# First attention: where the layer norm of a finished sequence is computed

**Trace summary.** How to read it: one execution, slowest core, us unless ns; L and a number is a source line. 1 busy time by engine, 2 the same in 40 slices (tenths; PEclk the granted TensorE clock), 3 DMA queues, 4 the chain that set the end, 5 groups by cost and what they waited for, 6 DMA issues and landing times.

```text
span 923.3 us, 13827 instructions
## 1 busy us (share of the span) xinstructions
PE 851.6 (92%) x4836; PEld 702.1 (76%) x4836; DVE 625.2 (68%) x970; ACT 449.6 (49%) x1196; POOL 279.1 (30%) x214
## 2 busy tenths in 40 slices
PE   4688989897899999899999889999999999999986
PEld 4467767675678888788888678888888888888765
DVE  6778888888585456654456857575766666767795
ACT  3698989897322333333247334343434333333433
POOL 1354545355020000000036343333333333333332
PEclk9899999998999999999999989999999999999998
DMA  8000000000123332332330201102030202010002
GB/s 288 24 23 2 24 1 0 0 2 1 58 68 102 102 102 86 120 103 103 101 125 1 114 1 42 74 11 104 0 114 0 114 0 114 0 46 1 11 1 92
DMA packets 17558, 52.51 MB, mean 57 GB/s; under 512 B 3568, under 2 KB 3568, under 8 KB 15600
## 3 DMA queue, kind: packets, MB, share of 16 engines
q1 hardware_dynamic: 17520, 52.02, 16.2%
HBM read 49.91 MB, written 2.10 MB: 56 GB/s over the span
## 4 chain that ended last, share of the span: by engine, by line
PE 60%; DVE 7%; ACT 4%; issue 1%; POOL 0%; ACTq 0%; POOLq 0%; DVEq 0%
PE banks L238 19%; PE banks L240 19%; PE banks L239 19%; PE banks L1759 2%; ACT wph L1241 2%; DVE a_otl L1453 1%; DVE a_stats L1529 1%; PE banks L1655 1%; DVE a_sc L1449 1%; ACT a_oth L1207 1%; DVE xr L1442 0%; DVE banks L1364 0%; ACT a_o L1230 0%; DVE x L195 0%; PE banks L1828 0%
## 5 line engine op out<-in xcount | busy, mean ns | idle before, releaser
L393 POOL TENSOR_TENSOR a_p<-a_p,a_rinv 128x1024 f32<-128x1024 f32 x64 | 94.6, 1499 | 125.0 <-DVE a_rinv L578 125.0
L432 ACT ACTIVATE a_p<-a_sc,a_nmax 128x256 f32<-128x256 f32 (+1 forms) x256 | 112.9, 449 | 16.8 <-DVE a_nmax L572 15.6
L238 PE MATMUL banks<-wph,a_oth 128*128 128x512 f32 x192 | 76.8, 400 | 4.1 <-DVE x L1468 3.5
L1377 DVE SCALAR_TENSOR_TENSOR a_o<-a_o,banks 128x512 f32<-128x512 f32 x28 | 19.2, 687 | 87.6 <-ACT a_o L1163 87.6
L239 PE MATMUL banks<-wpl,a_oth 128*128 128x512 f32 x192 | 76.2, 397 | 0.0
L240 PE MATMUL banks<-wph,a_otl 128*128 128x512 f32 x192 | 76.0, 396 | 0.0
L1163 ACT ACTIVATE a_o<-banks 128x512 f32<-128x512 f32 x28 | 16.7, 598 | 120.5 <-PE banks L240 113.4
L1117 POOL TENSOR_TENSOR wpl<-a_p_raw,wph 128x512 fp32r<-128x512 f32 x32 | 40.3, 1296 | 108.0 <-ACT wph L1241 108.0
L1207 ACT ACTIVATE a_oth<-banks 128x512 fp32r<-128x512 f32 x48 | 28.5, 599 | 71.7 <-PE banks L1759 71.7
L751 PE MATMUL banks<-ident,a_p 128*128 128x128 f32 x384 | 56.5, 285 | 3.2 <-ACT a_pt_k L465 3.2
L1449 DVE TENSOR_REDUCE a_sc<-xr 128x4 f32<-128x512 f32 (+2 forms) x48 | 58.3, 1214 | 0.6
(11 more groups left out here) (307 smaller groups left out, 2615.2 us busy)
## 6 DMA issues: line engine op xcount, KB each, us to landing
gu_raw<-ffn SPq DMA_DIRECT2D x28, 512.0 KB, 4.1
a_q_raw<-wqkv SPq DMA_DIRECT2D x7, 1536.0 KB, 7.6
a_p_raw<-wproj SPq DMA_DIRECT2D x8, 1024.0 KB, 4.8
d_raw<-ffn SPq DMA_DIRECT2D x28, 256.0 KB, 2.6
a_xs<-hidden SPq DMA_DIRECT2D x4, 512.0 KB, 3.3
x<-hidden SPq DMA_DIRECT2D x1, 2048.0 KB, 13.7
a_q_raw<-wqkv SPq DMA_DIRECT2D x4, 384.0 KB, 3.3
out<-a_q_raw SPq DMA_DIRECT2D x6, 256.0 KB, 2.0
```

Source lines behind the costliest of these rows:

```text
L238: nc.tensor.matmul(out, a[0], b[0], start=first, stop=False, skip_group_check=True)
L393: nc.gpsimd.tensor_tensor(p[:, c % 2, :, :], p[:, c % 2, :, :], spread(rinv[:, c % 2, t, :], 2, p.shape[-1]), ALU.mult).then_inc(done, 1)
L432: last = nc.scalar.activation(p[:, c % 2, j, :], s[:, c % 2, j, :], ACT.Exp, bias=nmax[:, c % 2, j:j + 1], accum_out=rsum[:, c % 2, t, j:j ...
L1377: own.link(nc.vector.scalar_tensor_tensor(out=gated[:], in0=th[:], scalar=1.0, in1=ps_g[:, e, :], op0=ALU.add, op1=ALU.mult))
```

**Timings so far.**

- median of 3 runs: 923.77 us (923.41 to 925.17)
- the profiled execution: time, span: 925.08 us, 923.3 us
- granted TensorE clock, mean: 0.983 of full speed
- busy TensorE matmul (PE): 851.6 us, 92%
- busy VectorE (DVE): 625.2 us, 68%
- busy ScalarE (ACT): 449.6 us, 49%
- busy GpSimd (POOL): 279.1 us, 30%

**Reference program.**

```python
def _layernorm(x, axis=-1, eps=1e-05):
    m = jnp.mean(x, axis=axis, keepdims=True)
    v = jnp.var(x, axis=axis, keepdims=True)
    return (x - m) / jnp.sqrt(v + eps)
...
    scores = jnp.einsum('bqhd,bkd->bhqk', q, k) * scale
    scores = jnp.where(causal[None, None], scores + bias[None], -jnp.inf)
    attn = jax.nn.softmax(scores, axis=-1)
    out = jnp.einsum('bhqk,bkd->bqhd', attn, v).reshape(b, s, h)
    return out @ Wo
...
    x = _layernorm(x + _L0_attn_ref(x, L0_attn_Wq, L0_attn_Wkv, L0_attn_Wo), axis=-1)
```

**Patch.** The means, variances and the power of a finished sequence's two tiles are computed by GpSimd in one row of small operations after its share of the sixth chunk; constants 1/512 and 1e-5 are filled once at the start. VectorE only takes the statistics, at the end of the sixth chunk, and applies the norm in the eighth, ahead of the low part of the next keys. The mean is held with its sign turned, so the norm adds it.

```diff
-def layer_norm_looped(nc, own, wait_rstd, tmp, sums, outs, var_ready):
-
-
-    st = tmp["stats"]
-    for t, x in enumerate(sums):
-        own.step(nc.vector.bn_stats(st[:, t, :], x))
-    own.settle()
-    own.step(nc.vector.tensor_tensor(tmp["mean2"][:], st[:, :, 1], st[:, :, 4], ALU.add))
-    own.step(nc.vector.tensor_tensor(tmp["gap"][:], st[:, :, 1], st[:, :, 4], ALU.subtract))
-    own.step(nc.vector.tensor_tensor(tmp["within"][:], st[:, :, 2], st[:, :, 5], ALU.add))
-    own.settle()
-    own.step(nc.vector.tensor_scalar_mul(tmp["mean"][:], tmp["mean2"][:], 0.5))
-    own.step(nc.vector.tensor_tensor(tmp["gap2"][:], tmp["gap"][:], tmp["gap"][:], ALU.mult))
-    own.step(nc.vector.tensor_scalar(tmp["biased"][:], tmp["within"][:], 1.0 / D, LN_EPS, ALU.mult, ALU.add))
-    own.settle()
-    nc.vector.scalar_tensor_tensor(out=tmp["ve"][:], in0=tmp["gap2"][:], scalar=0.25, in1=tmp["biased"][:],
-                                   op0=ALU.mult, op1=ALU.add).then_inc(var_ready, 1)
-    wait_rstd()
-    for t, (x, out) in enumerate(zip(sums, outs)):
-        own.step(nc.vector.tensor_scalar(out, x, tmp["mean"][:, t:t + 1], tmp["rstd"][:, t:t + 1], ALU.subtract, ALU.mult))
-    own.settle()
-
-
...
-        own_rows = sb("own_rows", [P, QH])
+        own_rows, one_in_d, eps = sb("own_rows", [P, QH]), sb("one_in_d", [P, 2]), sb("eps", [P, 2])
...
-        dve_own = sem("dve_own")
+        dve_own, stats_sb, x_sb, norm_own = sem("dve_own"), sem("stats_sb"), sem("x_sb"), sem("norm_own")
...
-        CONSTS = 11
+        CONSTS = 13
...
+            own.link(nc.gpsimd.memset(one_in_d[:], 1.0 / D))
+            own.link(nc.gpsimd.memset(eps[:], LN_EPS))
             assert own.k == CONSTS
             nc.gpsimd.memset(sh.dec[:], 0.0).then_inc(dec_zero, 1)
 
-            def power(b):
-                pool.wait_ge(var_sb, b + 1)
+            def moments(b):
+
+                st = tmp["stats"]
+                pool.wait_ge(stats_sb, 2 * b + 2)
+                nrm.step(nc.gpsimd.tensor_tensor(tmp["mean2"][:], st[:, :, 1], st[:, :, 4], ALU.add))
+                nrm.step(nc.gpsimd.tensor_tensor(tmp["gap"][:], st[:, :, 1], st[:, :, 4], ALU.subtract))
+                nrm.step(nc.gpsimd.tensor_tensor(tmp["within"][:], st[:, :, 2], st[:, :, 5], ALU.add))
+                nrm.settle()
+                half = sh.mhalf[:].broadcast_to([P, 2])
+                nrm.step(nc.gpsimd.tensor_tensor(tmp["mean"][:], tmp["mean2"][:], half, ALU.mult))
+                nrm.step(nc.gpsimd.tensor_tensor(tmp["gap2"][:], tmp["gap"][:], half, ALU.mult))
+                nrm.step(nc.gpsimd.tensor_tensor(tmp["biased"][:], tmp["within"][:], one_in_d[:], ALU.mult))
+                nrm.settle()
+                nrm.step(nc.gpsimd.tensor_tensor(tmp["gap"][:], tmp["gap2"][:], tmp["gap2"][:], ALU.mult))
+                nrm.step(nc.gpsimd.tensor_tensor(tmp["within"][:], tmp["biased"][:], eps[:], ALU.add))
+                nrm.settle()
+                nrm.link(nc.gpsimd.tensor_tensor(tmp["ve"][:], tmp["gap"][:], tmp["within"][:], ALU.add))
                 nc.gpsimd.tensor_tensor(tmp["rstd"][:], tmp["ve"][:], sh.mhalf[:].broadcast_to([P, 2]),
                                         ALU.pow).then_inc(rstd_sb, 1)
 
@@ -393,11 +387,14 @@
                         nc.gpsimd.tensor_tensor(p[:, c % 2, :, :], p[:, c % 2, :, :],
                                                 spread(rinv[:, c % 2, t, :], 2, p.shape[-1]), ALU.mult).then_inc(done, 1)
                     if before and c == 5:
-                        power(b - 1)
-
+                        moments(b - 1)
+
+            nrm = Own(pool, norm_own)
             work(0, False)
             with pool.Fori(1, S) as b:
+                nrm.enter(b - 1, 9)
                 work(b, True)
+                nrm.leave(S - 1)
...
-            def norm(b):
+            def statistics(b):
                 dve.wait_ge(res_sb, 2 * b + 2)
-                layer_norm_looped(nc, own, lambda: dve.wait_ge(rstd_sb, b + 1), tmp, [res[:, t, :] for t in range(2)],
-                                  [tile(b, t) for t in range(2)], var_sb)
+                for t in range(2):
+                    nc.vector.bn_stats(tmp["stats"][:, t, :], res[:, t, :]).then_inc(stats_sb, 1)
+
+            def normalised(b):
+                dve.wait_ge(rstd_sb, b + 1)
+                for t in range(2):
+                    nc.vector.tensor_scalar(tile(b, t), res[:, t, :], tmp["mean"][:, t:t + 1], tmp["rstd"][:, t:t + 1],
+                                            ALU.add, ALU.mult).then_inc(x_sb, 1)
 
...
                     if before and c == 5:
+                        if not (isinstance(b, int) and b == 1):
+                            dve.wait_ge(x_sb, 2 * (b - 1))
                         residual(b - 1)
...
-                    if before and c == 6:
-                        norm(b - 1)
+                    if before and c == 5:
+                        statistics(b - 1)
+                    if before and c == 7:
+                        normalised(b - 1)
...
                     if c == TAIL[0]:
+                        dve.wait_ge(x_sb, NT // 2)
...
             with dve.Fori(1, S - 1) as b:
-                own.enter(b - 1, 10)
                 work(b, STEPS, True, True)
-                own.leave(S - 2)
```

**Estimate beforehand.** VectorE's statistics looked like the limit in the seventh chunk, with ScalarE no further ahead. Two looped sequences lose 2.5 us together, the last gives 1.9: +0.6 us, 924.4 us, between 920.5 and 926.8 us.

**After the run.** Run time went up by 0.59%.

The changed kernel took 929.48 us (median of 5 runs, 928.09 to 930.79) against 923.77 us (5 runs, 923.41 to 925.17): ratio 1.0059, 95% interval 1.0044 to 1.0073, slower by 0.59% or some 5.7 us. The profiled execution has a span of 928.3 us against 923.3 us.

What follows compares the result with a forecast made beforehand.

Steps and rivals of the forecast that it cites:

- The two ways to a slower kernel: Last sequence gives nothing, or GpSimd's moments come late: about 926.3 us; slower had chance 0.31.
- VectorE's saved 2.4 us would not advance the queries: Looped sequences: 2.42 us of moments and waiting go, but ScalarE's copy comes 1.28 us later; queries' low part 0.2 us late.
- the normalisation ahead of the keys costs its 1.00 us: Eighth chunk, looped sequences: normalisation adds 1.00 us before the keys' low part, for which TensorE already waited 1.31 us.
- the 1.2 us that the prediction gave a looped sequence: Loss in each of two looped sequences, from late queries and normalisation before the keys: about 1.2 us, 2.5 us together.
- The last sequence: No next queries or keys; eighth chunk's maximum comes over 3 us earlier, ScalarE resumes about 1.9 us sooner.
- GpSimd's moments would be in time: GpSimd's nine small operations should end before the normalisation needs them; no cost counted.

**Why the prediction was wrong.**

The prediction was 924.4 us, no clear change; the kernel took 929.5 us. The two ways to a slower kernel that it named, a last sequence that gives nothing and moments on GpSimd that come late, did not occur. The main cause: the normalisation was put on VectorE directly in front of the low part of the next sequence's keys, for which TensorE already waits, and beside GpSimd's multiplications. In each of the two looped sequences (the numbers are those of sequence 2) it held up the keys by 2.29 us, TensorE then stood 3.42 us instead of 1.31, and its granted clock fell from 1.00 to 0.79 and then 0.92 in the two stretches that followed, which took another 1.27 us. With the normalisation alone moved behind the keys the kernel took 0.9969 of the time before instead of 1.0059, and the looped sequences ran as before the change (50.87 and 46.30 us against 50.86 and 46.25).

- **That VectorE's saved 2.4 us would not advance the queries: right.** It was argued that the early statistics delay scores, exponentials and the queries' copy by 1.28 us, so that the queries' low part starts 0.2 us late. It started 0.11 us late, after a wait of 3.66 us for ScalarE. With the statistics back in the seventh chunk and the normalisation behind the keys, the removed moments were worth only 1.2 us in a looped sequence, because VectorE then waited 2.46 us for that copy.
- **That the normalisation ahead of the keys costs its 1.00 us: the step that failed.** The size came from the old place, where GpSimd had just finished the power and was idle: 0.54 us a tile. In the new place it was 2.29 us: GpSimd had begun the first of its two multiplications for the seventh chunk 1 us earlier. The first tile ended at 178.91 + 1.195 = 180.1 us, 0.3 us after that multiplication (177.93 + 1.89 = 179.8 us); the second at 181.28 us, 0.3 us after GpSimd's second, at 181.00 us. So each tile ended only after the GpSimd instruction that ran beside it. With the normalisation moved to the head of the chunk, where GpSimd idles, the same instructions took 1.00 us for both tiles; in the sequence in which the clock held there, the loss was 1.09 us, close to the 1.2 us that the prediction gave a looped sequence. The Trainium skill, "SBUF — State Buffer", section "Who interferes with whom", states that a `tensor_scalar` of VectorE in its two-port mode and a GpSimd instruction lock each other out for the whole instruction. The trace agrees: 1.195 and 1.257 us beside GpSimd, 0.54 alone (the mode itself does not stand in the profile).
- **The clock: a missing term.** The prediction saw that TensorE already stood 1.31 us for the keys and counted a longer stand only as a delay. It did not ask what a longer stand does to TensorE itself: after 3.42 us the following matmuls took 0.62 us instead of 0.40, and the stretch to the values' copy lost 0.61 + 0.66 us. In the kernel with the normalisation at the head of the chunk the stand was 2.15 us both times; the clock fell once and held once, and the two sequences differ by 1.2 us.
- **The last sequence: right in sign, too large in this execution.** It was to give 1.9 us, from ScalarE's 3.15 us of waiting for the eighth chunk's maximum less 1.28 us of delay. It gave 1.19 us. The maximum did come early, but ScalarE's program first copies the transposed probabilities of an earlier chunk, and it waited for TensorE's transposes of them, twelve of which took 2.89 us here, at a granted clock of 0.55 from 225.0 to 228.0 us. The timeline of the changed kernel there, the eighth chunk's maximum, then the copies (L462) and the first exponential (L429):

```profile
223.81 1.21 DVE L577 TENSOR_REDUCE a_nmax<-a_sc 128x4 f32<-128x1024 f32 x1
...
226.16 0.60 ACT L462 ACTIVATE a_pt_k<-banks 128x512 f32<-128x512 f32 x1 [0.79 <-PE banks L757]
227.01 0.60 ACT L462 ACTIVATE a_pt_k<-banks 128x512 f32<-128x512 f32 x1 [0.26 <-PE banks L757]
227.51 0.50 ACT L429 ACTIVATE a_p<-a_sc,a_nmax 128x256 f32<-128x256 f32 x1
```

  The maximum was there at 225.0 us; the exponential started at 227.51 us, behind two waits for TensorE. With the normalisation moved behind the keys, which leaves the program of the last sequence as it is, the clock fell 0.8 us later, the first of the two waits was 0.22 us instead of 0.79, and the last sequence gave 1.76 us, close to the forecast. So most of what was missing here is the clock again. With the statistics back in the seventh chunk the last sequence gave 1.97 us in one kernel, at a clock of 0.83 over its second half, and 3.28 us in another with the same program there, at 1.00. So what the early statistics cost in this sequence, apart from the clock, is not shown.
- **That GpSimd's moments would be in time: right.** Its nine small operations and the power ran from 171.73 to 174.27 us, 4.6 us ahead of their use in sequence 2; in the last sequence they were done 1.8 us ahead.

The sum with the measured terms, those of sequence 2 taken for both looped sequences: twice (0.11 + 2.29 + 1.27) us, less 1.2 us, that is +6.1 us; the stretch measured +6.05 us and the medians +5.7.

**What to carry to other kernels.**

When work moves to another place on an engine, take its duration from what the other engines do at the new place, not from the old row; for VectorE beside GpSimd the two can differ by a factor of two, and the profile books the difference as busy time. Work that an engine sheds counts only up to the next wait behind it, here a copy of ScalarE's that was 1.2 us away. In front of an operand that TensorE already stands for, nothing should be added: the same work behind it was free, and after the longer stand the clock was lower too.

**What the runs showed of the hardware.**

The kernel before already waited for GpSimd in this way once in each norm. Its timeline in the seventh chunk of sequence 2:

```profile
164.74 2.89 POOL L393 TENSOR_TENSOR a_p<-a_p,a_rinv 128x1024 f32<-128x1024 f32 x2 [3.98 <-DVE a_rinv L578]
...
165.45 1.28 DVE L209 BATCH_NORM_STATS2 a_stats<-a_res 128x6 f32<-128x512 f32 x2
...
166.77 0.88 DVE L211 TENSOR_TENSOR a_mean<-a_stats 128x2 f32<-128x2 f32 x1
167.57 0.15 DVE L212 TENSOR_TENSOR a_gap<-a_stats 128x2 f32<-128x2 f32 x1
```

An addition of 2 numbers in each partition took 0.88 us in all three norms, its neighbour of the same shape 0.15: it ended at 167.65 us, when GpSimd's multiplications ended (164.74 + 2.89 = 167.63 us). The statistics, which read one operand from SBUF, ran beside the same multiplications at 1.28 us, as they do without them (1.27 us in the changed kernel). The same section of the Trainium skill's "SBUF — State Buffer" states that a VectorE instruction with two inputs in SBUF contends with a GpSimd instruction that reads SBUF, and one with a single input outside the two-port modes does not; the trace agrees with both.

In front of the first scores of the next sequence, TensorE's clock stayed at 1.00 after stands of 1.11 to 1.31 us, fell after those of 3.40 to 3.42 us, and after 2.15 us did one or the other. In the last sequence, after a stand of 1.74 us, it was 1.00 in one execution and 0.83 in another of the same program for that part, worth 1.3 us: two executions that differ by a microsecond there need not differ in their instructions. Nor does the mean clock alone give the price: the last sequence took 18.48 us with 0.82 over its second half, and 17.91 us, by the same program, with 0.66, where the clock fell later.
